# A GNN layer on one core: node blocks' products in portions, and h's products for r and z moved to another stage

**Trace summary.** How to read it: one execution, slowest core, us unless ns; L and a number is a source line. 1 busy time by engine, 2 the same in 40 slices (tenths; PEclk the granted TensorE clock), 3 DMA queues, 4 the chain that set the end, 5 groups by cost and what they waited for, 6 DMA issues and landing times.

```text
span 995.9 us, 21306 instructions
## 1 busy us (share of the span) xinstructions
PE 906.6 (91%) x5539; PEld 698.8 (70%) x5562; DVE 732.2 (74%) x2220; ACT 510.6 (51%) x1315; POOL 680.3 (68%) x719
## 2 busy tenths in 40 slices
PE   5899999999999959999898998999998999988995
PEld 3666666656666648888787887888877788764553
DVE  8777766746677627877787787778777777766998
ACT  1245555545555535655555555555555555544443
POOL 7466666646666647777777777777777777753877
PEclk9579999999999979999999999999999999998998
DMA  9656666656666567655565655555555555474783
GB/s 299 204 154 197 205 206 206 209 183 205 200 211 198 165 205 232 169 154 161 156 158 159 161 158 162 159 159 159 160 161 160 158 159 160 128 85 136 235 228 115
DMA packets 118669, 176.25 MB, mean 177 GB/s; under 512 B 15184, under 2 KB 88208, under 8 KB 118560
## 3 DMA queue, kind: packets, MB, share of 16 engines
q0 software_dynamic: 33216, 90.48, 31.4%
q1 hardware_dynamic: 80848, 79.98, 28.3%
q10 hardware_dynamic: 4496, 4.47, 1.4%
HBM read 117.62 MB, written 57.23 MB: 176 GB/s over the span
## 4 chain that ended last, share of the span: by engine, by line
PE 27%; DMA 22%; POOL 20%; issue 15%; DVE 11%; ACT 2%; DVEq 1%; POOLq 0%; ACTq 0%; SPq 0%
POOL arena L462 19%; DMA arena<-q_table,didx 15%; PE bank L1082 9%; DMA sorted_rows<-arena,dest_i 7%; PE bank L1109 5%; PE bank L1101 4%; DVE arena L760 2%; DVE arena L817 2%; PE bank L1173 2%; DVE xs L769 2%; PE bank L1110 1%; DVE arena L810 1%; POOL sorted_rows L448 1%; DVE arena L812 1%; DMA b_s<-in_b 1%
## 5 line engine op out<-in xcount | busy, mean ns | idle before, releaser
L462 POOL DMA_INDIRECT arena<-q_table,didx x416 | 395.6, 951 | 130.1 <-issue 109.4
L937 ACT ACTIVATE arena<-arena 128x256 f32<-128x256 f32 x416 | 173.8, 418 | 237.6 <-DVE arena L760 236.7
L1173 PE MATMUL bank<-arena,arena_r 128*128 128x257 f32 x832 | 256.5, 390 | 41.6 <-ACT arena L937 35.2
L448 POOL DMA_INDIRECT sorted_rows<-arena,dest_i x196 | 195.9, 999 | 129.9 <-ACT arena L864 81.8
L760 DVE TENSOR_TENSOR arena<-bank,arena 128x256 f32<-128x256 f32 x416 | 175.0, 421 | 118.1 <-DMA arena<-q_table,didx 103.8
L606 DVE TENSOR_SCALAR arena_r<-lane_code,code 128x336 fp32r<-128x336 f32 x392 | 143.2, 411 | 83.5 <-PE bank L1082 82.6
L769 DVE TENSOR_TENSOR xs<-xs,bank 128x257 f32 x416 | 174.1, 419 | 11.8 <-issue 4.5
L1156 PE MATMUL bank<-ident_r,arena_r 128*128 128x128 f32 x416 | 166.4, 400 | 10.6 <-DVE arena_r L754 10.6
L1173 PEld LDWEIGHTS bank<-arena,arena_r 128*128 128x128 f32 x832 | 126.3, 189 | 58.2 <-ACT arena L937 55.8
L1082 PE MATMUL bank<-arena_r 128*112 128x130 f32 x1176 | 157.8, 277 | 4.6 <-DVE arena_r L606 1.8
L933 ACT ACTIVATE arena_r<-bank 128x256 fp32r<-128x256 f32 x416 | 152.5, 367 | 10.3 <-PE bank L1157 10.3
(11 more groups left out here) (187 smaller groups left out, 1146.4 us busy)
## 6 DMA issues: line engine op xcount, KB each, us to landing
arena_r<-sorted_rows SPq DMA_DIRECT2D x104, 260.0 KB, 3.4
spill<-room SPq DMA_DIRECT2D x25, 512.0 KB, 3.4
arena<-in_ea SPq DMA_DIRECT2D x24, 512.0 KB, 4.3
arena<-q_table,didx POOLq DMA_INDIRECT x416
room<-spill SPq DMA_DIRECT2D x13, 512.0 KB, 3.9
arena<-spill SPq DMA_DIRECT2D x12, 512.0 KB, 3.9
xs<-in_x ACTq DMA_DIRECT2D x1, 3200.0 KB, 24.1
q_table<-q_tmp SPq DMA_DIRECT2D x25, 128.0 KB, 4.4
```

The lines of the kernel that those rows point to most:

```text
L448: pool.indirect_dma_start(out=sorted_rows, out_offset=bass.IndirectOffsetOnAxis(ap=dest_i[:, kc, c:c + 1], axis=0), in_=rowout[0:LN, s % 8 ...
L462: pool.indirect_dma_start(out=gath[:, t % NG, :], out_offset=None, in_=q_table, in_offset=bass.IndirectOffsetOnAxis(ap=didx[:, t % SR:t % ...
L937: A.activation(m_t[:, t % 4, 0:H], pre[:, t % 4, :], ACT.Relu).then_inc(m_ready, 1)
L1173: T.matmul(ps_seg[t % 2][:, 0:SW], oh[:, t % 8, :].bitcast(F32), m_t[:, t % 4, :], start=True, stop=True).then_inc(seg_psum, 1)
```

**Old kernel.**

| what | us |
|---|---|
| median of 3 runs (lowest, highest) | 995.36 (994.58, 1000.27) |
| the profiled execution's own time, and its span | 997.64, 995.9 |
| first sort on TensorE, last scatter issued by GpSimd | 35.55, 360.47 |
| first transposition of the gather stage on TensorE | 370.57 |
| first and last gather issued by GpSimd | 367.86, 889.03 |
| end | 995.9 |
| TensorE (matmuls) busy, whole span | 906.6 (91%) |
| GpSimd, VectorE, ScalarE busy, whole span | 680.3 (68%), 732.2 (74%), 510.6 (51%) |

**Computes.**

```python
h = relu(layernorm(x))
edge_in = concatenate([h[src], h[dst], edge_attr], axis=-1)
msg = relu(edge_in @ W1.T + b1) @ W2.T + b2
agg = segment_sum(msg, src, num_segments=3125)
gx = agg @ W_ih.T + b_ih
gh = h @ W_hh.T + b_hh
xr, xz, xn = split(gx, 3);  hr, hz, hn = split(gh, 3)
r = sigmoid(xr + hr);  z = sigmoid(xz + hz);  n = tanh(xn + r * hn)
return x + (1 - z) * n + z * h
```

**Patch.** In the sort stage, a node block's work is spread over ten superchunks, beginning at superchunk 10 + 7.5 b: the transposition, two portions of P and Q, two portions of h's product for n. The transposed h is stored to HBM. The products for r and z of blocks 0 to 22 are made in the gather stage from h reloaded from there: one half (r or z, 256 columns, with its bias) whole at every eighth tile, moved out by ScalarE after the next tile and stored to HBM by the queue that loads the edge rows. Those of blocks 23 and 24 are made between the two stages. The sort gets four PSUM banks instead of two, the terms of the gather stage three instead of four, with a wait for VectorE's read. Clearing the sums goes from VectorE to ScalarE. Before the sort stage, counting the bins no longer stands behind all the products that fold the weights, but between them.

```diff
+        ps_sort = bank[2:6]
-        ps_tr, ps_pre, ps_seg = bank[0:2], bank[2:6], bank[6:8]
+        ps_tr, ps_pre, ps_gh, ps_seg = bank[0:2], bank[2:5], bank[5], bank[6:8]
...
-            where = (2, 3, 5, 6) if kc == 1 else (0, 1, 4, 5) if kc + 1 < NCH else (0, 1, 2, 3)
-            return [(b, *where) for b in nodes]
+        TURN, PQ, GN = 0, (1, 3), (4, 5)
+        def node_at(b):
+            return 10 + 15 * b // 2
+        def blocks_at(s):
+            return [(b, s - node_at(b)) for b in range(NB) if 0 <= s - node_at(b) < 10]
+        LATE = NB - 2
+        def order(b):
+            return b - LATE if b >= LATE else b + 2
+        def half_tile(b, part, c):
+            return 4 + 8 * (2 * b + part)
...
             for t in range(SR, NT, GRP):
                 load_group(t)
-                if t < SR + 3 * GRP:
-                    r = (t - SR) // GRP
-                    load_gates(r, r)
-                    load_x(r, r)
+                for b in range(LATE):
+                    if t - SR < half_tile(b, 1, 1) + 4 <= t - SR + GRP:
+                        if b == UB:
+                            for r in range(2):
+                                sp.wait_ge(g_stored[r], 16 * (UB + 2) // 2)
+                            for r in range(3, UB):
+                                load_gates(r, r)
+                        store_gates(b)
+                        if b + HB < LATE:
+                            load_hT(b + HB)
...
-                if s >= 2:
-                    pe.wait_ge(sorted_moved, s - 1)
+                if s >= 4:
+                    pe.wait_ge(sorted_moved, s - 3)
...
-            def gh(b, part):
-                lo, n = ((0, 512), (512, 256))[part]
-                if b > 0:
-                    pe.wait_ge(gh_ready, 2 * b)
-                for c in range(2):
-                    T.matmul(bank[2 + part][:, 0:n], hT[:, c, :], whh_s[:, c, lo:lo + n], start=(c == 0), stop=False)
-                T.matmul(bank[2 + part][:, 0:n], ones_r[:, :], brow[:, H + lo:H + lo + n], start=False, stop=True
-                         ).then_inc(gh_psum, 1)
+            def gn(b, c):
+                acc = bank[0][:, 2 * P:2 * P + H]
+                T.matmul(acc, hT[:, b % 2, c, :], whh_s[:, c, 2 * H:G3], start=(c == 0), stop=False)
+                if c == 1:
+                    T.matmul(acc, ones_r[:, :], brow[:, 3 * H:4 * H], start=False, stop=True).then_inc(gn_psum, 1)
+            def hidden(b, part, c):
+                lo = part * H
+                if b < LATE:
+                    one, h_T = ps_gh, hT_in[:, b % HB, c, :]
+                    if part == 0 and c == 0:
+                        pe.wait_ge(hT_loaded[b % HB], 16 * (b // HB + 1))
+                    if c == 0:
+                        pe.wait_ge(gh_ready, 2 * order(b) + part)
+                else:
+                    one, h_T = bank[6 + part], hT[:, b % 2, c, :]
+                    if b > LATE and c == 0:
+                        pe.wait_ge(gh_ready, part + 1)
+                T.matmul(one[:, 0:H], h_T, whh_s[:, c, lo:lo + H], start=(c == 0), stop=False)
+                if c == 1:
+                    T.matmul(one[:, 0:H], ones_r[:, :], brow[:, H + lo:2 * H + lo], start=False, stop=True
+                             ).then_inc(gh_psum, 1)
...
+                    for b, at in blocks_at(s):
+                        if at == TURN:
                             transpose_h(b)
+                        for c in range(2):
+                            if at == PQ[c]:
+                                pq(b, c)
+                            if at == GN[c]:
+                                gn(b, c)
...
+            for b in range(LATE, NB):
+                for part in range(2):
+                    for c in range(2):
+                        hidden(b, part, c)
...
-                acc = ps_pre[t % 4][:, 0:H]
+                acc = ps_pre[t % 3][:, 0:H]
+                if t >= 3:
+                    pe.wait_ge(pre_ready, t - 2)
...
                 node_sums(t)
+                for b in range(LATE):
+                    for part in range(2):
+                        for c in range(2):
+                            if t == half_tile(b, part, c):
+                                hidden(b, part, c)
...
+            for g in range(7):
+                count(g)
+                if g == 1:
+                    pe.wait_ge(wc_in, 32)
+                    fold_weights(0)
+                if g == 3:
+                    fold_weights(1)
+            fold_bias()
```

More of the change, by code:

```diff
@@ L40 @@
 UB = 6
+HB = 4
 PR = 3
@@ L110, in gnn_layer @@
         whh_s = room[:, 1024:2560].rearrange("p (c n) -> p c n", c=2)
-        g_tmp = room[:, 2560:2560 + 2 * GW].rearrange("p (r n) -> p r n", r=2)
+        nh_tmp = room[:, 2560:2560 + 4 * H].rearrange("p (r n) -> p r n", r=2)
+        hT = room[:, 3584:3584 + 2 * H].rearrange("p (r c n) -> p r c n", r=2, c=2)
+        blk, rank_f = room[:, 4096:4096 + P], room[:, 4096 + P:4096 + 2 * P]
+        g_out = room[:, 0:4 * H].rearrange("p (r n) -> p r n", r=2)
+        hT_in = room[:, 2560:2560 + HB * H].rearrange("p (r c n) -> p r c n", r=HB, c=2)
         w2_s = room[:, 3584:4096].rearrange("p (c n) -> p c n", c=2)
-        x_in = room[:, 3072:3072 + 3 * H].rearrange("p (r n) -> p r n", r=3)
+        x_in = room[:, 3840:3840 + 3 * H].rearrange("p (r n) -> p r n", r=3)
         dst_i = sb("dst_i", [P, EC], I32)
@@ L190, in gnn_layer @@
         gath = cut(0, NG, H)
-        m_t = cut(8256, 4, SW)
-        pre = cut(9284, 4, H)
+        m_t = cut(8448, 4, SW)
+        pre = cut(9476, 4, H)
         oh = cut(0, 8, P, of=arena_r)
@@ L210, in gnn_layer @@
         wc_in, node_w_in, w1c_in, bias_in = sem("wc_in"), sem("node_w_in"), sem("w1c_in"), sem("bias_in")
+        b2_in, blk_read = sem("b2_in"), sem("blk_read")
+        nh_stored, hT_stored = [[sem(f"{n}_stored{r}") for r in range(2)] for n in ("nh", "hT")]
+        hT_loaded = [sem(f"hT_loaded{r}") for r in range(HB)]
+        gn_psum, gn_ready = sem("gn_psum"), sem("gn_ready")
         zeros_made, spare_cleared, tails_cleared = sem("zeros_made"), sem("spare_cleared"), sem("tails_cleared")
@@ L308, in load_edges, with store_hT, store_q, store_nh @@
                 sp.dma_start(ea_in[:, kc % 2, 0:n, :], ea_v[:, kc * CH:kc * CH + n, :]).then_inc(ea_loaded[kc % 2], 16)
-            def store_nodes(b):
+            def store_hT(b):
+                sp.wait_ge(hT_ready, b + 1)
+                sp.dma_start(hT_table[:, b, :], hT[:, b % 2, :, :].rearrange("p c n -> p (c n)")
+                             ).then_inc(hT_stored[b % 2], 16)
+            def store_q(b):
                 sp.wait_ge(q_ready, b + 1)
                 sp.dma_start(q_v[:, b, :], q_tmp[:, :]).then_inc(q_stored, 16)
-                sp.wait_ge(gh_ready, 2 * b + 2)
+            def store_nh(b):
                 sp.wait_ge(h_ready, b + 1)
-                sp.dma_start(spill_v[:, b, :], g_tmp[:, b % 2, :]).then_inc(g_stored[b % 2], 16)
+                sp.wait_ge(gn_ready, b + 1)
+                sp.dma_start(spill_v[:, b, 2 * H:GW], nh_tmp[:, b % 2, :]).then_inc(nh_stored[b % 2], 16)
             load_edges(2)
[L318 to L325, removed]
+            for s in range(SC + 2):
+                if s % (2 * J) == 3 and 2 < s // (2 * J) + 2 < NCH:
+                    load_edges(s // (2 * J) + 2)
+                for b, at in blocks_at(s):
+                    if at == 1 and b < LATE:
+                        store_hT(b)
+                    if at == 5:
+                        store_q(b)
+                    if at == 7:
+                        store_nh(b)
+            def load_hT(b):
+                if b >= HB:
+                    sp.wait_ge(gh_psum, 2 * order(b - HB) + 2)
+                sp.dma_start(hT_in[:, b % HB, :, :].rearrange("p c n -> p (c n)"), hT_table[:, b, :]
+                             ).then_inc(hT_loaded[b % HB], 16)
+            def store_gates(b):
+                r = order(b) % 2
+                sp.wait_ge(gh_ready, 2 * order(b) + 2)
+                sp.dma_start(spill_v[:, b, 0:2 * H], g_out[:, r, :]).then_inc(g_stored[r], 16)
             def load_group(t):
@@ L339, in load_gates @@
                              ).then_inc(gu_loaded[r], 16)
+            for j in range(J):
+                sp.wait_ge(scattered[j], 16 * KN)
             for t in range(0, SR, GRP):
                 load_group(t)
-            sp.wait_ge(g_stored[0], 16 * (NB - NB // 2))
-            sp.wait_ge(g_stored[1], 16 * (NB // 2))
-            sp.wait_ge(gh_psum, 2 * NB)
+            for r in range(2):
+                sp.wait_ge(nh_stored[r], 16 * len(range(r, NB, 2)))
+                sp.wait_ge(hT_stored[r], 16 * len(range(r, LATE, 2)))
+            for b in range(HB):
+                load_hT(b)
+            for b in range(LATE, NB):
+                store_gates(b)
             for t in range(SR, NT, GRP):
                 load_group(t)
-                if t < SR + 3 * GRP:
-                    r = (t - SR) // GRP
```

(156 more changed lines are left out.)

48 lines of the change are left out of this document (23 added, 25 removed).

**Forecast.** TensorE was taken to bound the sort stage and GpSimd's issue the gather stage; 995.4 - 38 (sort) + 6 (gather) - 3 (counts) = 960 us, range 944 to 982.

**After the run.** The edit saved 3.0% of the run time.

| | before | after |
|---|---|---|
| median (lowest, highest), us | 995.08 (994.58, 1000.27) | 974.92 (964.82, 988.49) |
| ratio, 95% interval | | 0.970 [0.9651, 0.975] |
| the profiled execution's own time, and its span, us | 997.64, 995.9 | 964.82, 963.1 |
| first sort on TensorE to first gather on GpSimd | 35.55 to 367.86: 332.31 | 33.46 to 337.81: 304.35 |
| first to last gather | 367.86 to 889.03: 521.17 | 337.81 to 858.24: 520.43 |

The changed kernel's four runs lie 24 us apart; the median is that of all four, while this ratio and those further on are of runs within 1.5% of the fastest, here 964.82 and 967.25 us. The differences by stage add up to the change of the span: 2.1 us ahead of the first sort, 28.0 in the sort stage, 0.7 in the gather stage, 2.0 behind it, 32.8 in all.

A forecast was written before the change was run, and what follows sets the result against it.

The forecast's parts named there:

- the gather stage takes them up: Gather stage: TensorE needs 1.22 us a tile with a 1.32 us half every eighth tile, within GpSimd's 1.26 us.
- the margin of the prediction: Gather stage: TensorE's 1.22 us a tile against GpSimd's 1.26; fits with little to spare, gathers running 12 tiles ahead.
- 6 us back: Gather stage: 6 us added for three term banks instead of four and for hT's loads and gates' stores sharing queues.
- 38 us off: Sort stage: 23 of 25 r and z product blocks leave, 53 us of TensorE's time; 38 us gain taken.
- some waits for picks and scatters: Sort stage: new waits expected while TensorE stays the limit, at about 272 us against GpSimd's floor of 245.
- the range: Whole kernel: predicted time between 944 and 982 us, around 960 us.
- the portions: Sort stage: other node products cut up so that no single one holds up GpSimd's scatters for long; no separate size.
- The earlier counts: Before the sort stage: counts no longer stand behind the folded weights, 3 us off.

**Why the prediction was right, and which terms were mis-sized.**

**The main cause.** The kernel became faster because h's products for r and z left the sort stage, where TensorE sets the pace. With these products alone taken out of the kernel before (their bias kept, nothing added elsewhere) the time went from 995.47 to 971.11 us, ratio 0.9776 [0.9745, 0.9806], and the sort stage, from the first sort to the first gather, from 332.3 to 305.5 us. The whole change brought that stage to 304.35 us and the ratio to 0.970 [0.9651, 0.975]. With the products made once more in the sort stage of the changed kernel the time was 989.32 us, ratio 0.9925.

**Right: the gather stage takes them up.** The prediction put a half of a node block at 1.32 us at every eighth tile and concluded that TensorE would need 1.22 us a tile where GpSimd issues a gather every 1.26. Measured were 1.27 us for the half and 1.10 us for a tile, so eight tiles with a half take 10.16 us against some 10.03 of GpSimd's. That is a hair over, not under; the margin of the prediction was not there. It costs nothing because TensorE loses only about 6 us by the last half. From the issue of a gather to the use of its row the delay grew from 6.15 to 12.52 us, ten tiles of the twelve or more by which the gathers run ahead, so by the program some two more tiles would have begun to hold GpSimd up. The prediction gave 6 us back for this stage, for one PSUM bank less and for shared queues; measured were -0.7: from first to last gather 521.17 us before, 520.43 after. That term was mis-sized. TensorE, busy 99.80 of 100 us, was not the limit of this stage, because its lag behind GpSimd's issue still fitted into the buffers.

**Right in mechanism, mis-sized: the sort stage.** The prediction took 38 us off for 53 us of TensorE's work removed; it allowed for some waits for picks and scatters and did not ask what they would do to TensorE's clock. Measured were 28.0 us in the profiled run. The waits did more than wait: where a scatter landed late TensorE stood still (5.24 us in one place), its granted clock fell from 1.00 to 0.50 and stayed there for some 20 us each time. Windows of 120 to 200 and 200 to 300 us had a mean clock of 0.90 and 0.88, that is 0.2 x 80 + 0.24 x 100 = 40 us at half clock, where the kernel before had none (1.00 in the same windows). With one idle product ahead of each of the 196 sorts, some 21 us of additional work (an estimate: 0.11 us each, half of the 0.23 us from 223.42 to 223.65 us by which a product of twice the columns precedes the next in the changed kernel), the clock of these windows was 1.00 and 0.97, the stage took 295.0 us, 37.3 less than before, and the time was 957.16 us (955.28 to 959.03), ratio 0.9621 [0.959, 0.9652]. Three runs of the changed kernel itself took 960.01, 970.24 and 973.25 us at mean clocks of 0.953, 0.939 and 0.932.

What the clock cost can be estimated from two profiled runs of the changed kernel. A mean clock of 0.88 over its sort stage of 304.35 us means about 73 us at half clock, and 0.83 over one of 314.21 us about 107, so each us at half clock goes with some 0.29 us of time; what the late scatters themselves cost is in that figure. The kernel before, with 0.95 over 332.31 us, had about 33 us of it. The 40 us more in the profiled run of the changed kernel make some 12 us, about the 10 that are missing from the 38. So by this estimate about a quarter of the expected 38 us was lost with the clock in the profiled run, and more in others; 960 us, the forecast, is what the changed kernel took in the run with its highest mean clock.

**Luck in the sum.** The forecast took off 35 us in all, and the profiled run (964.82 us, the fastest of the four) showed 32.8 in its span. That the two lie so close is partly luck, because two errors nearly cancelled: 10 us too much were taken off in the sort stage, and some 7 too much given back in the gather stage. The median of all four runs, 974.92 us, lies 15 us above the forecast and inside the range.

The Trainium skill, in "TensorE: Matmul & The Clock Gate", section "HAM oscillation — how this bites in real kernels", says that waits between bursts of matmuls let the clock fall again and again and that the work should be arranged so that TensorE stays warm. The trace agrees, with 0.50 within and behind the 5.24 us of waiting, and adds that putting less work on TensorE can bring such waits about.

**Not borne out: the portions.** The prediction held that short portions of the other node products keep the scatters fed, and put no number on it. With P, Q and n's product whole again the changed kernel took 962.63 us (960.16 to 970.58): nothing was lost by that.

**Right and small.** The earlier counts took 2.1 us off the time ahead of the first sort (3 were forecast). A gain not forecast is 2.0 us behind the last gather; no run isolated it.

**Open.** Why a scatter lands late now and then was not tried; from 228 to 230 us, in the wait of 5.24 us, the DMA engines moved 298 GB/s against 200 on average from 200 to 300, which does not show that one is the cause of the other. Nor was it tried whether moving the transposed h ahead of the waiting moves in ScalarE's queue would keep TensorE from standing still.

**What to carry to other kernels.**

When work leaves an engine whose clock depends on how it is kept busy, reckon the gain at the clock that the thinned stage will have: read the granted clock by windows over the whole stage before and after, not over the whole span, where it moved only from 0.967 to 0.948. If a stage at nearly full TensorE load is relieved and its runs spread by 2%, try a cheap product ahead of each wait; here some 21 us of idle work brought the ratio from 0.970 to 0.962 (8 us; 15 to 18 us between the medians of all runs) and the runs to within 4 us of each other. Work moved under another engine's issue rate was free here because the lag stayed within the buffers, so compare per-period times and the run-ahead, not busy shares.

**What the runs showed of the hardware.**

- TensorE's clock fell to 0.50 within a wait of 5.24 us, and after a stretch of 5 us with 2.98 us of work. The first of these stretches at 0.50 lasted 20 us, with the rows showing matmuls busy 5.00 of 5.00 us in each window from 120 to 135 us; the other lasted some 23 us.
- One and the same program, the changed kernel, had a mean clock of 0.88 and of 0.83 over its sort stage in two runs, and the stage took 304.35 and 314.21 us.
- GpSimd's indirect gathers took the same 521.17, 520.43, 520.05 and 519.81 us from first to last in the kernel before, the changed one, the one with the products taken out, and the one with idle products, with TensorE's load and the DMA traffic (158 to 183 GB/s from 400 to 840 us) different in each: 0.95 us an instruction and 0.30 between.
